# Scans of 256 columns with the initial value as an operand, in place of scans over 514 columns

### Which function is being tuned?

```python
w = exp(-exp(time_decay + tanh(xw @ decay_w1) @ decay_w2))   # decay of each channel and token
r, k, v = xr @ Wr.T, xk @ Wk.T, xv @ Wv.T                    # (B, L, 32, 16)

def step(s, inp):                       # s: (B, H, 16, 16), starts at s0
    k_l, v_l, w_l, r_l = inp
    a = k_l[..., :, None] * v_l[..., None, :]
    out = einsum('bhs,bhst->bht', r_l, faaaa * a + s)
    return a + w_l[..., None] * s, out

_, y = lax.scan(step, s0, (k, v, w, r))
x = x + groupnorm(y) * silu(xg @ Wg.T) @ Wo.T
x = x + sigmoid(xr2 @ fWr.T) * (relu(xk2 @ fWk.T) ** 2 @ fWv.T)
```

### Which lines change?

A scan now covers one row of 256 columns, and takes its initial value from `s0` as a per-partition operand. There are four scans for each slot where there were two, and `pw` has one copy of the decay and no column of zeros. Column 0 of the state is still written by ScalarE, since GpSimd's product reads it, and GpSimd now waits for it. VectorE waits for no copy; in the second half it waits for the state that GpSimd wrote to `s0` in the first.

```diff
-        pw = sb("pw", [P, 2, 2, N + 1])
+        pw = sb("pw", [P, 2, N])
...
-                    wait(act, scan_set, 2 * SLOTS * (s - 1))
-                    if s < 2:
-                        act.wait_ge(consts_set, 4)
-                    nc.scalar.activation(pw[:, par, :, 1:N + 1], e_w[:, par, :].unsqueeze(1).to_broadcast([P, 2, N]),
-                                         ACT.Exp, scale=-1.0).then_inc(w_set, 1)
+                    wait(act, scan_set, Q * SLOTS * (s - 1))
+                    nc.scalar.activation(pw[:, par, :], e_w[:, par, :], ACT.Exp, scale=-1.0).then_inc(w_set, 1)
...
                 if i == 0:
                     dve.wait_ge(w_set, s + 1)
-                dve.wait_ge(first_set, n + 1)
+                if b:
+                    dve.wait_ge(carry_set, SLOTS * g + i + 1)
                 dve.wait_ge(kv_set, n + 1)
-                for e in range(2):
-
-                    both = four[:, 2 * e:2 * e + 2, :].rearrange("p q t -> p (q t)")
-                    nc.vector.tensor_tensor_scan(both, pw[:, par, :, :].rearrange("p q t -> p (q t)"), both, 0.0,
-                                                 ALU.mult, ALU.add).then_inc(scan_set, 1)
+                for q in range(Q):
+                    column = four[:, q, 1:N + 1]
+                    nc.vector.tensor_tensor_scan(column, pw[:, par, :], column, s0[:, g, i, q:q + 1], ALU.mult, ALU.add)\
+                        .then_inc(scan_set, 1)
...
-            nc.vector.memset(pw[:, :, :, 0], 0.0).then_inc(consts_set, 1)
...
                 four = state[:, n % BUFS]
-                pool.wait_ge(scan_set, 2 * n + 2)
+                pool.wait_ge(first_set, n + 1)
+                pool.wait_ge(scan_set, Q * n + Q)
```

More of the change, by code:

```diff
@@ L682, in _ @@
             act.dma_start(small["first"][:], dram["first"]).then_inc(small_in["first"], 16)
-            act.wait_ge(consts_set, 4)
+            act.wait_ge(consts_set, 3)
             nc.scalar.activation(unread[:, :], eps[:, :], ACT.Exp)
@@ L958, in _ @@
                 nc.gpsimd.tensor_copy(ln[n][:, :, 0], states[:, n - 1, :]).then_inc(ln_edge[n], 1)
-            pool.wait_ge(consts_set, 4)
+            pool.wait_ge(consts_set, 3)
             steps = {"stats": stats, "shift": shift, "split_w": split_w, "mix": mix, "read": read, "variance": variance,
```

### Where does the old version spend its time?

One profiled execution on the slowest core, in us unless ns is written; L12 is line 12 of the kernel. 1 busy time (PEld: TensorE's weight loads), 2 busy tenths in 40 slices (PEclk: granted clock), 3 DMA queues, 4 the chain that ended last, 5 costly groups with the idle time before them and its releaser, 6 DMA issues. The chain is left out here.

```text
span 300.5 us, 3148 instructions; the slowest of 8 cores (295.6 to 300.5 us)
## 1 busy us (share of the span) xinstructions
PE 219.2 (73%) x1052; PEld 136.7 (46%) x1052; DVE 220.9 (74%) x277; ACT 73.4 (24%) x198; POOL 155.0 (52%) x121
## 2 busy tenths in 40 slices
PE   5696791924951958487975496197489799889995
PEld 1365671601740535255743262064246547434854
DVE  1662715999399999999079799979999998346512
ACT  1350331302363112011221121012422212105311
POOL 3363750556453769859735297329838366511100
PEclk9699598775695768677988579669958959999999
DMA  7996025554020565510055445484651400000101
GB/s 188 288 323 232 2 61 132 134 171 188 1 70 0 120 167 126 124 43 2 28 131 123 105 108 126 131 230 127 184 151 40 128 9 0 35 0 0 37 4 66
DMA packets 9439, 31.07 MB, mean 103 GB/s; under 512 B 1168, under 2 KB 2832, under 8 KB 8400
## 3 DMA queue, kind: packets, MB, share of 16 engines
q1 hardware_dynamic: 8704, 26.58, 32.5%
q10 hardware_dynamic: 720, 4.30, 4.7%
HBM read 11.94 MB, written 1.05 MB: 43 GB/s over the span
## 5 line engine op out<-in xcount | busy, mean ns | idle before, releaser
L805 DVE TENSOR_TENSOR_SCAN state<-pw,state 128x514 f32<-128x514 f32 x64 | 100.5, 1610 | 19.9 <-ACT state L642 16.6
L931 POOL TENSOR_TENSOR state<-state,pr 128x1024 f32<-128x1024 f32 x32 | 74.4, 2327 | 15.0 <-DVE state L805 13.8
L795 DVE TENSOR_TENSOR state<-state,ps_k 128x1024 f32<-128x1024 f32 x32 | 38.6, 1207 | 7.1 <-DMA state<-v_first 5.5
L936 POOL TENSOR_TENSOR head_rs<-head_var,minus_half 128x16 f32<-128x16 f32 x8 | 25.0, 3128 | 27.3 <-ACT head_var L652 27.3
L461 PE MATMUL ps_y<-state,c_later 128*32 128x256 f32 x256 | 27.0, 507 | 15.4 <-POOL state L931 7.7
L928 POOL COPY c_later<-state 128x4 f32<-128x4 f32 x16 | 5.0, 315 | 37.6 <-DVE state L805 37.6
L476 PE MATMUL ps_f<-fin_y,c_later 128*128 128x256 f32 x16 | 7.6, 570 | 21.3 <-DVE fin_y L824 21.3
L358 PE MATMUL ps_a<-mixed_g,W_Wg 128*128 128x256 f32 x64 | 20.0, 471 | 0.0
L413 PE MATMUL ps_d<-t_stack,mix_w 128*128 128x256 f32 x28 | 8.7, 415 | 14.0 <-issue 9.7
L461 PEld LDWEIGHTS ps_y<-state,c_later 128*32 128x32 f32 x256 | 6.0, 125 | 26.3 <-POOL state L931 9.3
L514 PE MATMUL ps_a<-W_fWr,channel 128*128 128x512 f32 x32 | 17.2, 689 | 0.0
(11 more groups left out here) (105 smaller groups left out, 352.3 us busy)
## 6 DMA issues: line engine op xcount, KB each, us to landing
state<-v_first SPq DMA_DIRECT2D x16, 514.0 KB
state<-xxx SPq DMA_DIRECT2D x16, 514.0 KB
x_all<-in_x SPq DMA_DIRECT2D x4, 256.0 KB, 14.6
W_Wv<-in_Wv ACTq DMA_DIRECT2D x1, 1024.0 KB, 10.1
W_Wk<-in_Wk ACTq DMA_DIRECT2D x1, 1024.0 KB, 10.1
W_Wr<-in_Wr ACTq DMA_DIRECT2D x1, 1024.0 KB, 13.7
W_Wg<-in_Wg ACTq DMA_DIRECT2D x1, 1024.0 KB, 16.3
W_Wo<-in_Wo SPq DMA_DIRECT2D x1, 1024.0 KB, 9.8
```

What stands on the lines that cost most here:

```text
L795: nc.vector.tensor_tensor(four[:, :, 1:N + 1], four[:, :, 1:N + 1], ps_k[par][:, 0:N].unsqueeze(1).to_broadcast([P, Q, N]), ALU.mult)\
L805: nc.vector.tensor_tensor_scan(both, pw[:, par, :, :].rearrange("p q t -> p (q t)"), both, 0.0, ALU.mult, ALU.add).then_inc(scan_set, 1)
L931: nc.gpsimd.tensor_tensor(four[:, :, 0:N], four[:, :, 0:N], pr[:, s % 2, :].unsqueeze(1).to_broadcast([P, Q, N]), ALU.mult).then_inc(rs_se ...
L936: nc.gpsimd.tensor_tensor(head_rs[:, :, :], head_var[:, :, :], minus_half[:, :].rearrange("p (t h) -> p t h", t=TILES), ALU.pow)\
```

### What were the times without the change?

| | |
|---|---|
| median of 3 runs | 303.77 us (303.58 to 311.04) |
| profiled execution | 302.27 us; span 300.5 us on the slowest core, 295.6 on the fastest |
| TensorE busy | 219.2 us, 73% of the span |
| VectorE busy | 220.9 us, 74% |
| GpSimd busy | 155.0 us, 52% |
| ScalarE busy | 73.4 us, 24% |
| scans on VectorE (L805) | 64 in 100.5 us |

### Did it help?

Run time went up by 1.9%.

The changed kernel took 310.02 us (median of 4 executions, 308.45 to 313.16), the kernel before 303.67 us beside it. The ratio is 1.0193, 95% interval 1.0146 to 1.024: slower, and the interval leaves open whether by more than 2%.

A forecast was written before the change was run, and what follows sets the result against it. The prediction took VectorE to bound the stretch in which the states are scanned. From 303.8 us it took 6 for the removed wait and added 7.5 for the shorter scans: 305 us, range 298 to 311.

The forecast's parts named there:

- VectorE bounds the stretch of the scans: While the states are scanned, VectorE sets the time, and its later work feeds the chain that ends last.
- 20 to 24 of every 25 us: VectorE's claimed busy time throughout the stretch in which the states are scanned.
- about 6 were to come back: VectorE's scans: of 16.6 us waiting for ScalarE's copy of the first column, a gain of about 6 us.
- The longest wait (8.5 us): Before the scan at 150.95 us: no gain, the earlier scan just turns it into a wait on the v-row DMA.
- the wait of 5.1 us near 82 us: Before the scan at 82.65 us: a real gain, since ScalarE stood behind the tanhs and the data was there.
- all before 142 us: Where the gain of about 6 us on VectorE was to fall in the kernel's run.
- 0.3 to 0.4 us a slot: VectorE's added cost for two more scan starts and four operands in each slot.
- two starts of 0.08: Per slot on VectorE: two more scans, each with a fixed part of 0.08 us, estimated from small products.
- four operands of 0.05 to 0.07 us: Per slot on VectorE: each scan's initial value from SBUF costs 0.05 to 0.07 us more.
- its 10: Total added cost of the cut scans on VectorE: 10 us over 32 slots.
- 7.5 us were to reach the end: Of the scans' 10 us, some 7.5; the rest falls where VectorE waits anyway, first slots and before 154 us.
- the rival: Scans interleave better with GpSimd, fixed part nearly nothing: 6 us plus 3 gained, 295 us; faster by over 2%: chance 0.12.

### Why the prediction came out as it did

The main cause, outright: the scans with an operand cost more than the wait gave back, and in the first comparison a pair of cores with a slow TensorE came on top. The removed wait for ScalarE's copy was worth 5 to 6 us: with that wait alone put back, the stretch from the first product to the last scan grew from 208.1 to 213.1 us on two single cores that started alike, and from 208.0 to 214.2 by the medians of eight. Against that stood the cost of the short scans. With the wait in place they made this stretch 8.8 us longer than before (214.2 for 205.4), and most of it is the initial value as an operand, 0.06 us in each of 128 scans: with a constant in its place the stretch fell from 207.8 to 201.4 us, each on one core, of two different chips.

The balance on VectorE is a loss of 1.3 to 2.6 us (medians of 206.7, 207.3 and 208.0 us in three profiled executions, for 205.4 before) and 1.6 on one core. The whole kernel lost 0.6 and 0.9% in two repeated comparisons on eight cores. The first comparison had 1.9%. There, in the profiled execution, a pair of cores ran TensorE at a granted clock of 0.81 from 250 us on while the other six were at 0.98 or more, and what follows the last scan took 56.5 us in place of 48.3. Of the 6.5 us by which the longest span grew, that is 3.4.

Step by step, with 305 us predicted, 298 to 311 as its range, and 310.02 measured beside 303.67:

- VectorE bounds the stretch of the scans. It does: it was busy 24 of 25 us from 200 to 250 us before and after, and with 0.24 us a slot taken from its scans that stretch fell by 6.4 us. It was not busy for 20 to 24 of every 25 us all along, as the prediction says: from 75 to 100 us it was 19.3 and from 125 to 150 us 17.1, where its two longest waits stand.
- Of the 16.6 us of waiting for ScalarE's copy, about 6 were to come back. 5 to 6 did. The longest wait (8.5 us) did turn into one on the DMA of the next rows, 7.05 us in its place, and the wait of 5.1 us near 82 us was the main gain. The gain was not all before 142 us: the prediction put the wait of 1.75 us near 172 us at nothing, without a reason. With the wait put back it stood there again, and the lag behind the changed kernel grew from 3.8 us at the first product of the second half to 5.5 at the fifth.
- Cutting the scans was to cost 0.3 to 0.4 us a slot. An undisturbed slot went from 2.35 to 2.68 us, or 0.33. But the terms that the prediction gives, two starts of 0.08 and four operands of 0.05 to 0.07 us, add up to 0.36 to 0.44, or 12 to 14 us over 32 slots, and not to its 10. The operand was sized rightly, though from two operations that differ in more than the operand; one more start costs about 0.05 us. That the 10 us came out near the measured 10.6 is luck in part: a start priced too high and a sum taken too low.
- Of that cost 7.5 us were to reach the end, and the sum was +1.5 us. With the wait in place 8.8 of 10.6 us did, by medians of eight cores in one profiled execution each; by the four cores that took least with the wait (212.7 to 213.3 us) it was 7.7. So this share was right or up to 1.3 us too low, and the loss on VectorE was 1.3 to 2.6 us where 1.5 was foreseen. The 305 us also rest on a time of 303.8 for the kernel before, which took 301.5 and 301.59 beside the repeats; there the changed kernel took 302.57 and 305.32.
- Shorter scans were to interleave better with GpSimd only in the rival. They don't: beyond the median of 0.726 us for each of the 128 scans there are 116.6 - 92.9, or 23.7 us of hold-ups, and beyond 1.229 for each of the 64 it was 100.5 - 78.7, or 21.8.
- The prediction had no term for TensorE's clock behind the last scan. Without the pair at 0.81 the longest core of the profiled execution would have been 3.4 us shorter, most of the way from the 310 us measured to 305. The range held the time partly by luck. Whether the changed schedule makes pairs of cores more prone to it stays open: long pairs of cores stood in six of the changed kernel's first six executions, in none of its next twelve and in one of the last six; in the kernel before, in four of thirteen, none of seventeen and one of eleven.

The Trainium skill, page "DVE: opcode table, instruction layouts, handler registers and perf-mode slots", section "6. Datapath and trigger behaviour", says that the built-in scan runs at half throughput. The trace comes near to it: a scan of 514 columns starts 1.15 us after the one before, and one of 256 with a constant after (2.44 - 0.665) / 3, or 0.59 us, where 0.665 us is the median duration of that scan. So a column costs 0.56 us / 258, or 2.2 ns, against 1.2 ns a column in the product of 1,024 (1.21 us).

### What carries over to other kernels?

Removing a wait is worth what the next thing isn't waiting for anyway: here 16.6 us of idle time on the bounding engine held 5 to 6 us of gain, and the row after each wait told which. Price a change of operand kind by instruction and count: 0.06 us is nothing in one scan and more than 6 us in 128 on the engine that sets the end. Before a difference of 1 to 2% of an eight-core program is put down to the edit, compare spans and the granted clock core by core, or run both kernels on one core, and compare the stretch that the change touches: of 3.9 us on one core, 1.6 lay in it.

### What did the runs show of the hardware?

- TensorE's granted clock can differ between pairs of cores in the same part of the same program, here what follows the last scan: 0.81 from 250 us on cores 2 and 3, 1.00 on cores 0 and 1. Why, no run here shows. The Trainium skill, page "TensorE: Matmul & The Clock Gate", section "Seeing it yourself", tells of a peak-current limiter that takes the whole die to 13/16 (81.2%) when a third core starts dense matmuls. The value is that of the trace; the extent is not, since here two cores (2 and 3) of a die's four were held and two not. That it is a current limit no run here shows.
- A copy of 128x4 elements on VectorE took 0.14 us alone and 2.12 us when GpSimd's product had started 0.07 us ahead of it, until that ended. The Trainium skill, page "SBUF — State Buffer", section "🔬 SBUF: two separate sides", describes a port pair of VectorE and GpSimd that whoever starts first holds for the whole instruction. The trace agrees for this tiny copy. It fits the scans too: two of them at 120.22 us in the kernel before took 4.60 us together, for 2.35 undisturbed, beside products of GpSimd from 119.59 to 123.73 us.
- A per-partition operand as a scan's initial value cost 0.06 us in a scan of 256 columns (a median of 0.726 us, for 0.665 with a constant). Whether that is the same at other lengths no run here shows.
